# An attention and feed-forward block on one core: late bulk loads, a first batch split on VectorE, a third batch projected in pieces

## The chip, the cores and the metric

One core of a Trainium2 chip runs the whole block. The metric is the device time of one execution in microseconds; lower is better. The kernel before took 357.9 us in the median of three runs (356.8 to 358.0).

## The reference, cut to what matters

x has 16 batches of 256 positions with 128 features. `ga` and `gb` are sign(g) * max(|g|, 0.25).

```python
mod = (silu(c) @ wmod).reshape(16, 6, 1, 128)      # sa, ca, ga, sb, cb, gb
h = layernorm(x) * (1 + ca) + sa
q, k, v = h @ w_q.T, h @ w_k.T, h @ w_v.T          # 16 heads of 8
q, k = rope(q), rope(k)
att = softmax(q @ k.T / sqrt(8))                   # 256 x 256 for each head
x = x + ga * ((att @ v) @ w_o.T)
h = layernorm(x) * (1 + cb) + sb
h = s0 * ([h, -h] @ sign(k0)); h = relu(h) * 2     # 256 -> 512
h = s1 * (h @ sign(k1)); h = relu(h) * 2           # 512 -> 512
x = x + gb * (s2 * (h @ sign(k2)))                 # 512 -> 128
```

## The kernel before, in words

**Work on one batch.** VectorE takes the statistics of x (`measure`), x is normalised into `XH`, TensorE turns it (`turn_x`, L1031), and ScalarE scales it into `HT` (`modulate`). TensorE projects q and k. The first three batches (`early`, `PROLOGUE = 3`) are projected both plain and with their pairs swapped, into banks of their own (`START`, the banks of the later shifted scores), and VectorE multiplies both with the table `ROPE` into `TURNED` (`turn_q` L762, `turn_k` L768). Later batches are projected plain only (`project_qk`), multiplied in one instruction (`turn_qk` L772), and four DMAs on SP's queue exchange the partner rows into `SWAPPED` (`swap` L304).

**Split and stack.** The rotated sum `QK` is split into three bf16 parts so that bf16 products of parts give f32 accuracy: part 1 is the rounded sum, part 2 the rounded rest, part 3 what is left (`QKP`). On GpSimd this is `rotate_and_split` (L393), five operations. The six products of parts are laid side by side in the contraction rows of `ST[b.slot]` by six DMAs of 128 KB (`stack` L284, source line L292): one once part 1 is ready, three once part 2 is, two once part 3 is. For batch 0 two of the six are issued on ScalarE's queue (`share_of_stack` L649). For batch 0 GpSimd makes parts 1 and 2 and VectorE the sum, the rest and part 3 (`sum_parts`, `rest_part`, `third_part`).

**Maxima, then scores again.** Softmax wants each row's maximum. TensorE makes all scores of a batch once for the maxima (`scores_for_max` L1073, two heads a step, eight steps), VectorE reduces them (`maxima` L780), GpSimd splits the maxima into bf16 parts (`split_max` L421, L428 to L434), TensorE turns them (`turn_max` L1098), ScalarE copies them, and SP's queue puts them as further rows into the stack (`max_rows` L294). Then TensorE makes the scores a second time, shifted by the maxima (`shifted_scores` L1086), ScalarE takes the exponentials, and TensorE weighs the values (L1126).

**The loop.** An `iteration(b)` has eight steps of two heads each. It makes the shifted scores of batch b; the maxima of batch b+1 (heads 8 to 15, steps 0 to 3) and b+2 (steps 4 to 7, from step 4 on its stack is needed); the projection of b+3 at step 0, whose product VectorE makes at step 0 and whose split GpSimd makes last in its iteration, behind `split_max(b+1)`; the normalisation of b+4 on GpSimd and `turn_x` of it at step 7; and the tail of b-1 (turn, normalise, project, add). All engines' orders are written out by hand, and semaphores hold them together. SP's queue is one of these orders (`iteration` L320): clear the row of maxima of b+3's slot, swap b+3, write the maxima of b+1, stack b+3. What waits in it holds all that is behind it.

**The prologue.** SP issues all loads first: x in chunks (batches 0, 1, 2 and 3, 4 to 7, 8 to 15; `load_x` L257, L258), the weights, and last the feed-forward's weights U0, U1, U2 (L276 to L278). Then come the stacks of batches 0, 1, 2 and the maxima of batch 0. TensorE projects batches 0, 1, 2 and then starts the first pass of scores for the maxima (`first_pass`): eight steps of batch 0, four of batch 1, with the turn of x of batch 3 in between. VectorE makes eight maxima of batch 0, with the products of batch 2 (L766, L770) after the second and the statistics of batch 4 after the fifth, then four maxima of batch 1. GpSimd splits batches 1 and 2 before the maxima of batch 0, and writes the constants of the values' blocks after them (`constants` L357). Iteration 0 is written out, iterations 1 to 8 are a loop of four bodies run twice, and 9 to 15 are written out again. The feed-forward follows in eight groups.

## Time and profile before

| | us |
|---|---|
| median of three runs | 357.9 |
| lowest, highest | 356.8, 358.0 |
| the profiled execution | 357.69 |
| its span, first to last instruction | 355.9 |

The span and the time of the profiled execution differ by 1.8 us, which lie around the instructions. Times inside the trace count from the start of the span. Engines are PE (TensorE's matmuls; PEld its weight loads), DVE (VectorE), ACT (ScalarE), POOL (GpSimd); SPq and ACTq are the queues on which SP and ScalarE issue DMAs. L12 is line 12 of the kernel. A row of the timeline gives start, duration, engine, line, operation, what is written and read, its shape and count, and in brackets the idle time before it and what ended that. Rows of one kind are merged when they follow each other, and their durations then reach from the first start to the last end.

### The profile page before, as it was taken

The numbers are of one execution on the slowest core, as the hardware profiler recorded it, in microseconds if no ns is written. First come the engines' busy times: TensorE is split into PE (matmuls) and PEld (weight loads), VectorE is DVE, ScalarE is ACT, GpSimd is POOL, SyncE is SP. The second block draws the span as 40 slices with busy tenths as digits, with TensorE's granted clock in tenths as the row PEclk, the third lists the DMA queues.
The fourth block names the chain that finished last, engine by engine and source line by source line (L and its number), as shares of the span: only waits on it lengthen the run. The fifth ranks groups of instructions, "written<-read, shape, count | busy, mean of one in ns | idle before, by whom it ended". The sixth has DMA issues, their size and how long they took to land.

```text
span 355.9 us, 8622 instructions
## 1 busy us (share of the span) xinstructions
PE 320.2 (90%) x2873; PEld 192.5 (54%) x2873; DVE 276.1 (78%) x473; ACT 224.5 (63%) x438; POOL 174.4 (49%) x281
## 2 busy tenths in 40 slices
PE   2854799999999999999999998788999999999995
PEld 2631344454544445444445543333588888888883
DVE  3879889989989989989989889951666775677452
ACT  3250577877778778778778777777544554454442
POOL 4577576775775865865865573223031233023100
PEclk9985799999999999999999999998999999999999
DMA  6964054424423424424424422000000000000000
GB/s 181 292 138 114 22 172 101 117 52 101 107 70 95 111 51 104 111 48 108 110 52 108 108 64 63 7 9 0 2 2 31 0 29 29 29 0 30 29 29 29
DMA packets 39676, 25.43 MB, mean 71 GB/s; under 512 B 4048, under 2 KB 39264, under 8 KB 39520
## 3 DMA queue, kind: packets, MB, share of 16 engines
q1 hardware_dynamic: 39200, 24.80, 26.9%
q10 hardware_dynamic: 448, 0.27, 0.4%
q8 instruction: 16, 0.26, 0.3%
q14 instruction: 12, 0.10, 0.1%
HBM read 5.12 MB, written 2.11 MB: 20 GB/s over the span
## 4 chain that ended last, share of the span: by engine, by line
PE 75%; DVE 10%; ACT 6%; DMA 3%; issue 3%; SPq 1%; POOL 0%; ACTq 0%; DVEq 0%
PE OT L1126 16%; PE S L1094 12%; PE S L1237 8%; PE S L1238 8%; DVE NMAX L785 5%; PE P L1056 4%; PE S L1082 3%; PE P L1157 3%; PE P L1141 3%; PE P L1069 2%; ACT OTS L565 2%; PE S L1227 2%; PE P L1246 2%; PE P L1247 2%; PE S L1228 2%
## 5 line engine op out<-in xcount | busy, mean ns | idle before, releaser
L785 DVE TENSOR_REDUCE NMAX<-S 128x4 f32<-128x1024 f32 x128 | 153.7, 1217 | 17.6 <-PE S L1082 16.7
L560 ACT ACTIVATE PT<-S 128x512 f32<-128x512 f32 x256 | 139.3, 598 | 20.5 <-PE S L1094 18.7
L1094 PE MATMUL S<-ST 64*128 64x256 bf16 x512 | 84.9, 275 | 6.7 <-ACT PT L560 4.5
L1082 PE MATMUL S<-ST 64*128 64x256 bf16 x512 | 83.2, 284 | 8.3 <-DVE NMAX L785 7.4
L1126 PE MATMUL OT<-PT,VS 128*32 128x256 f32 x1024 | 69.4, 389 | 0.0
L898 DVE SCALAR_TENSOR_TENSOR LO<-S,HI 128x512 fp32r<-128x512 f32 x64 | 41.6, 686 | 32.5 <-ACT HI L615 31.7
L1094 PEld LDWEIGHTS S<-ST 64*128 64x128 bf16 x512 | 33.4, 94 | 47.1 <-ACT PT L560 32.3
L615 ACT ACTIVATE HI<-S 128x512 fp32r<-128x512 f32 x60 | 32.8, 605 | 35.5 <-PE S L1238 35.5
L1237 PE MATMUL S<-HI,W 128*128 128x512 f32 x128 | 51.5, 403 | 0.0
L1238 PE MATMUL S<-LO,W 128*128 128x512 f32 x128 | 50.5, 395 | 0.0
L470 POOL TENSOR_TENSOR FHLO<-FH,FHHI 128x512 fp32r<-128x512 f32 x8 | 10.3, 1292 | 66.0 <-DVE FHHI L880 66.0
L1082 PEld LDWEIGHTS S<-ST 64*128 64x128 bf16 x512 | 32.6, 95 | 14.7 <-DVE NMAX L785 11.1
L1126 PEld LDWEIGHTS OT<-PT,VS 128*32 128x32 f32 x1024 | 26.9, 110 | 25.0 <-issue 13.3
L428 POOL TENSOR_TENSOR NPART<-NMAX,NZERO 128x32 bf16<-128x32 f32 x16 | 4.0, 252 | 57.8 <-DVE NMAX L785 57.8
L1237 PEld LDWEIGHTS S<-HI,W 128*128 128x128 f32 x128 | 24.0, 188 | 5.4
L1238 PEld LDWEIGHTS S<-LO,W 128*128 128x128 f32 x128 | 24.1, 188 | 5.3
L418 POOL TENSOR_TENSOR QKP<-QK,QKP 128x512 bf16<-128x512 f32 x16 | 18.6, 1162 | 2.3
L533 ACT ACTIVATE HT<-P,MOD 128x256 f32<-128x256 f32 x16 | 9.0, 564 | 14.3 <-PE P L1040 10.5
L407 POOL TENSOR_TENSOR QKP<-REST,QKP 128x512 bf16<-128x512 f32 x15 | 17.3, 1154 | 1.2
L404 POOL TENSOR_TENSOR REST<-QK,QKP 128x512 f32<-128x512 f32 x15 | 17.4, 1160 | 0.0
L777 DVE TENSOR_TENSOR TURNED<-P,ROPE 128x1024 f32<-128x1024 f32 x13 | 15.9, 1224 | 1.7 <-PE P L1056 0.9
L577 ACT ACTIVATE MROW<-P 128x256 bf16<-128x256 bf16 x16 | 6.1, 383 | 17.0 <-PE P L1108 17.0
(123 smaller groups left out, 458.9 us busy)
## 6 DMA issues: line engine op xcount, KB each, us to landing
ST<-QKP SPq DMA_DIRECT2D x94, 128.0 KB, 2.5
SWAPPED<-TURNED SPq DMA_DIRECT2D x52, 64.0 KB, 2.0
out<-OUT SPq DMA_DIRECT2D x8, 256.0 KB, 2.1
X<-in_x SPq DMA_DIRECT2D x1, 1024.0 KB, 8.9
ST<-MROW SPq DMA_DIRECT2D x16, 64.0 KB, 2.0
GA<-gate_rows SPq DMA_DIRECT2D x1, 1024.0 KB, 4.7
ST<-NOROW SPq DMA_DIRECT2D x12, 64.0 KB, 2.1
ROPE<-in_rope SPq DMA_DIRECT2D x1, 512.0 KB, 5.2
```

Source lines behind the costliest of these rows:

```text
L404: pool.tensor_tensor(REST[:, :, :], QK[:, :, :], QKP[b.pair][:, :, 0, :], ALU.subtract).then_inc(rest_ready, 1)
L407: pool.tensor_tensor(QKP[b.pair][:, :, 2, :], REST[:, :, :], QKP[b.pair][:, :, 1, :], ALU.subtract).then_inc(part3, 1)
L418: pool.tensor_tensor(QKP[b.pair][:, :, 1, :], QK[:, :, :], QKP[b.pair][:, :, 0, :], ALU.subtract).then_inc(part2, 1)
L560: act.activation(PT[:, h % (2 * QUAD), :, :], S2[h % 2][:, :, :], ACT.Exp).then_inc(exp_ready, 1)
L615: act.activation(HI[layer][:, kb, :], layer_bank(g, layer, kb), ACT.Relu).then_inc(hi_ready, 1)
L785: dve.tensor_reduce(NMAX[:, b.pair, :, :, j].rearrange("p t a -> p a t"), S1[j % 2][:, :, :, :], AX.X, ALU.max, negate=True).then_inc(max_ ...
L898: dve.scalar_tensor_tensor(LO[layer][:, kb, :], layer_bank(g, layer, kb), 0.0, HI[layer][:, kb, :].bitcast(f32), ALU.max, ALU.subtract).th ...
L1082: ins = pe.matmul(S1[j % 2][:, a, t, :], rows[:, 0, t * LANES:(t + 1) * LANES], rows[:, 1, :], start=True, stop=True)
L1094: ins = pe.matmul(S2[h % 2][:, t, :], rows[:, 1, t * LANES:(t + 1) * LANES], rows[:, 0, :], start=True, stop=True)
L1126: ins = pe.matmul(OT[BLOCK * c:BLOCK * c + BLOCK, 0 if packed else 1, :], value_block(b.slot, quad, t, c), PT[:, h % (2 * QUAD), t, :], st ...
L1237: pe.matmul(layer_bank(g, 1, f), w, HI[0][:, kb, :], start=(kb == 0), stop=False)
L1238: ins = pe.matmul(layer_bank(g, 1, f), w, LO[0][:, kb, :], start=False, stop=(kb == BLOCKS - 1))
```

## The change

SP keeps the loads that the first three batches need at the front. x of batches 4 to 7 is issued behind batch 0's stack; x of batches 8 to 15 and U0 to U2 behind all of iteration 0's DMAs (`load_late`). The maxima rows of batch 0 come ahead of batch 2's stack. VectorE makes all five operations of batch 0's split (`rotate_and_split_first`), ahead of its products of batch 1. Batch 2 is no longer projected before the first pass: q and k are made in eight matmuls of 128 columns (`project_piece`) between the steps of batch 0's first pass, ScalarE copies both banks into the new tile `RAW`, and GpSimd multiplies the copies with `ROPE` in one operation and splits the result (`turn_copies`, `rotate_and_split`) after `split_max` of batch 0. Batch 3 is normalised on GpSimd, and its turn of x comes after batch 0's first pass. GpSimd writes only the first round of constants before `split_max(0)`. VectorE takes the statistics of batch 4 after the maxima. The loop runs over iterations 2 to 9 and not 1 to 8.

```diff
-FIRST_X = 4
+FIRST_X = 3
+LOOPED = (2, 10)
...
# SP
-            load_x(3)
-            load_x(4)
-            sp.dma_start(U0[:, :, :], k0.rearrange("(s p) n -> p s n", s=2)).then_inc(ffn_loaded, 16)
-            sp.dma_start(U1[:, :, :], k1.rearrange("(s p) n -> p s n", s=BLOCKS)).then_inc(ffn_loaded, 16)
-            sp.dma_start(U2[:, :, :], k2.rearrange("(s p) n -> p s n", s=BLOCKS)).then_inc(ffn_loaded, 16)
+            def load_late():
+                load_x(4)
...
-            for n in range(PROLOGUE):
-                whole_stack(Batch(0, n))
+            whole_stack(Batch(0, 0))
+            load_x(3)
+            whole_stack(Batch(0, 1))
             max_rows(Batch(0, 0))
+            whole_stack(Batch(0, 2))
+            iteration(Batch(0, 0))
+            load_late()
             sp.wait_ge(norow_set, 1)
-            iteration(Batch(0, 0))
+            iteration(Batch(0, 1))
             with sp.Fori(0, 2) as turn:
                 for j in range(RING):
-                    iteration(Batch(turn, 1 + j))
-            for b in range(9, BATCHES):
+                    iteration(Batch(turn, LOOPED[0] + j))
+            for b in range(LOOPED[1], BATCHES):
                 iteration(Batch(0, b))
# GpSimd
+            def turn_copies(b):
+                pool.wait_ge(raw_copied, 2)
+                wait(pool, part1, b.known)
+                pool.tensor_tensor(TURNED[:, :, :], RAW[:, :, :], ROPE[:, :, :], ALU.mult).then_inc(turned_k, 1)
...
-            pool.wait_ge(turned_k, 1)
-            first_part(Batch(0, 0))
-            pool.wait_ge(sum_ready, 1)
-            pool.wait_ge(part1, 1)
-            second_part(Batch(0, 0))
-            deviation(Batch(0, 3))
             rotate_and_split(Batch(0, 1))
+            normalise(Batch(0, 3))
+            constants(0)
+            pool.memset(NOROW[:, :], 0.0).then_inc(norow_set, 1)
+            split_max(Batch(0, 0))
+            turn_copies(Batch(0, 2))
             rotate_and_split(Batch(0, 2))
-            split_max(Batch(0, 0))
-            for r in range(RING):
+            for r in range(1, RING):
                 constants(r)
-            pool.memset(NOROW[:, :], 0.0).then_inc(norow_set, 1)
             iteration(Batch(0, 0))
# ScalarE
             share_of_stack(4, part2)
+            share_of_stack(5, part3)
             copy_v(Batch(0, 1))
             copy_modulation()
-            share_of_stack(5, part3)
             modulate(Batch(0, 2))
             row_ones(2)
+            row_ones(3)
+            for n, (which, ready) in enumerate((("q", q_ready), ("k", k_ready))):
+                act.wait_ge(ready, PROLOGUE)
+                act.activation(RAW[:, n, :], START[which], ACT.Copy).then_inc(raw_copied, 1)
             copy_v(Batch(0, 2))
-            row_ones(3)
             modulate(Batch(0, 3))
# VectorE
+            def rotate_and_split_first(b):
+                halves = TURNED[:, :, 0:SEQ], TURNED[:, :, SEQ:2 * SEQ]
+                parts = QKP[b.pair]
+                dve.wait_ge(turned_k, 1)
+                dve.tensor_tensor(parts[:, :, 0, :], *halves, ALU.add).then_inc(part1, 1)
+                dve.tensor_tensor(QK[:, :, :], *halves, ALU.add).then_inc(sum_ready, 1)
+                dve.wait_ge(part1, 1)
+                dve.wait_ge(sum_ready, 1)
+                dve.tensor_tensor(parts[:, :, 1, :], QK[:, :, :], parts[:, :, 0, :], ALU.subtract).then_inc(part2, 1)
+                dve.tensor_tensor(REST[:, :, :], QK[:, :, :], parts[:, :, 0, :], ALU.subtract).then_inc(rest_ready, 1)
+                dve.wait_ge(rest_ready, 1)
+                dve.wait_ge(part2, 1)
+                dve.tensor_tensor(parts[:, :, 2, :], REST[:, :, :], parts[:, :, 1, :], ALU.subtract).then_inc(part3, 1)
...
             turn_k(first)
-            sum_parts(first)
-            measure(fourth)
-            normalise(third)
-            rest_part(first)
-            third_part(first)
-            dve.wait_ge(eye_loaded, 16)
-            dve.tensor_copy(EYEB[:, :], EYE[:, :]).then_inc(eyeb_set, 1)
+            rotate_and_split_first(first)
             turn_q(second)
             turn_k(second)
-            normalise(fourth)
+            normalise(third)
+            measure(fourth)
             for j in range(STEPS):
                 maxima(first, j)
-                if j == 1:
-                    turn_q(third)
-                    turn_k(third)
-                if j == 4 and DVE_AT["statistics"] > 1:
-                    measure(Batch(0, 4))
+                if j == 0:
+                    dve.wait_ge(eye_loaded, 16)
+                    dve.tensor_copy(EYEB[:, :], EYE[:, :]).then_inc(eyeb_set, 1)
             for j in range(LEAD):
                 maxima(second, j)
-            for n in range(5):
-                dve.wait_ge(x_loaded[n], 16)
+            measure(Batch(0, 4))
             iteration(Batch(0, 0))
+            iteration(Batch(0, 1))
+            dve.wait_ge(x_loaded[4], 16)
# TensorE
+            turn_x(third)
...
-            first_pass(0, range(1, 3))
-            turn_x(Batch(0, PROLOGUE))
-            first_pass(0, range(3, STEPS))
+            for j in range(1, STEPS):
+                first_pass(0, range(j, j + 1))
+                if j <= 2 * TILES:
+                    project_piece(third, "q", WQ, q_ready, turned_q, 2, j - 1)
+                for piece in {5: (0, 1), 6: (2,), 7: (3,)}.get(j, ()):
+                    project_piece(third, "k", WK, k_ready, turned_k, 2, piece)
+            project_v(third)
+            turn_x(fourth)
             first_pass(1, range(0, 2))
-            turn_max(Batch(0, 0))
+            turn_max(first)
             first_pass(1, range(2, LEAD))
+            pe.wait_ge(raw_copied, 2)
             iteration(Batch(0, 0))
             pe.wait_ge(pick_loaded, 16)
             pe.wait_ge(ones_set, RING)
+            iteration(Batch(0, 1))
```

## Rows read from the trace of the kernel before

**Rows 1.** The page: the chain that ended last, by engine.
```profile
PE 75%; DVE 10%; ACT 6%; DMA 3%; issue 3%; SPq 1%; POOL 0%; ACTq 0%; DVEq 0%
```

**Rows 2.** The chain of waits, 0 to 75 us: start, us, what carried it.
```profile
17.57 4.49 DMA ST<-QKP
...
22.57 0.28 DVE NMAX L785
...
34.62 0.25 POOL NPART L434
...
38.90 2.02 PE P L1056 x4
```

**Rows 3.** The timeline of VectorE, 11 to 18 us.
```profile
11.71 0.49 DVE L704 BATCH_NORM_STATS2 BN<-X 128x6 f32<-128x128 f32 x2 [0.83 <-DMA X<-in_x]
...
13.09 0.69 DVE L932 TENSOR_TENSOR QK<-TURNED 128x512 f32<-128x512 f32 x1
...
15.17 1.64 DVE L939 TENSOR_TENSOR REST<-QK,QKP 128x512 f32<-128x512 f32 x1
16.85 0.69 DVE L944 TENSOR_TENSOR QKP<-REST,QKP 128x512 bf16<-128x512 f32 x1
```

**Rows 4.** Windows: PE, PEld, DVE, ACT, POOL busy us, clock, DMA share, GB/s.
```profile
12.00:16.00 4.00, 3.35 (x19) 2.74 (x17) 3.90 (x13) 0.96 (x2) 3.22 (x4) 1.00 1.11 351
16.00:20.00 4.00, 2.43 (x18) 2.06 (x17) 3.97 (x7) 2.32 (x5) 3.07 (x4) 1.00 1.16 215
```

**Rows 5.** The timeline of VectorE, 18 to 38 us.
```profile
18.79 1.55 DVE L721 TENSOR_SCALAR XH<-X,MEANVAR,RSTD 128x128 f32<-128x128 f32 x2
...
29.44 0.47 DVE L704 BATCH_NORM_STATS2 BN<-X 128x6 f32<-128x128 f32 x2
...
30.11 8.18 DVE L785 TENSOR_REDUCE NMAX<-S 128x4 f32<-128x1024 f32 x7
```

**Rows 6.** The timeline of GpSimd, 34 to 61 us.
```profile
34.80 0.72 POOL L359 MEMSET VS<- 128x736 f32 x1
...
39.71 0.61 POOL L384 TENSOR_TENSOR XH<-CENTRED,SCALER 128x256 f32<-128x256 f32 x1
...
47.76 1.27 POOL L391 TENSOR_TENSOR QK<-TURNED,SWAPPED 128x512 f32<-128x512 f32 x1
...
52.75 1.16 POOL L407 TENSOR_TENSOR QKP<-REST,QKP 128x512 bf16<-128x512 f32 x1
...
60.70 1.28 POOL L391 TENSOR_TENSOR QK<-TURNED,SWAPPED 128x512 f32<-128x512 f32 x1
```

**Rows 7.** The timeline of TensorE: step 4 of iteration 0, turn of maxima, step 4 of iteration 2.
```profile
45.57 0.28 PE L1094 MATMUL S<-ST 64*128 64x256 bf16 x1
...
48.47 0.29 PE L1108 MATMUL P<-EYEB,NPART 128*128 128x128 bf16 x2
...
72.30 0.28 PE L1094 MATMUL S<-ST 64*128 64x256 bf16 x1
```

**Rows 8.** The timeline of SP's queue: start, us that the issues took.
```profile
8.40 2.58 SPq L276 DMA_DIRECT2D U<-in_k  x1
...
11.89 1.30 SPq L278 DMA_DIRECT2D U<-in_k  x1
...
50.28 4.99 SPq L292 DMA_DIRECT2D ST<-QKP  x6
...
56.17 2.57 SPq L308 DMA_DIRECT2D SWAPPED<-TURNED  x4
```

**Rows 9.** DMA issues, 0 to 60 us: KB each, median us from issue to landing.
```profile
ST<-QKP SPq DMA_DIRECT2D x22, 128.0 KB, 2.5
X<-in_x SPq DMA_DIRECT2D x1, 1024.0 KB, 8.9
...
SWAPPED<-TURNED SPq DMA_DIRECT2D x8, 64.0 KB, 2.0
...
U<-in_k SPq DMA_DIRECT2D x1, 64.0 KB, 7.1
```

More of the change, by code:

```diff
@@ L125, in adaln_block @@
         SWAPPED = sb("SWAPPED", [LANES, 2, SEQ])
+        RAW = sb("RAW", [LANES, 2, 2 * SEQ])
         QK = sb("QK", [LANES, 2, SEQ])
@@ L495, in _ @@
             pool.wait_ge(ga_loaded, 16)
+            iteration(Batch(0, 1))
             with pool.Fori(0, 2) as turn:
                 for j in range(RING):
-                    iteration(Batch(turn, 1 + j))
-            for b in range(9, 14):
+                    iteration(Batch(turn, LOOPED[0] + j))
+            for b in range(LOOPED[1], 14):
                 iteration(Batch(0, b))
@@ L671, in _ @@
             iteration(Batch(0, 0))
+            iteration(Batch(0, 1))
             with act.Fori(0, 2) as turn:
                 for j in range(RING):
-                    iteration(Batch(turn, 1 + j))
-            for b in range(9, BATCHES):
+                    iteration(Batch(turn, LOOPED[0] + j))
+            for b in range(LOOPED[1], BATCHES):
                 iteration(Batch(0, b))
@@ L1050, in project, with project_piece @@
                 ins.then_inc(ready, 1)
+            def project_piece(b, which, w, ready, free, free_at, piece):
+                if piece == 0:
+                    wait(pe, hT_ready, b.count(1, 1))
+                    wait(pe, free, free_at)
+                bank, s, t = projection_bank(b, which), piece // TILES, piece % TILES
+                at = s * SEQ + t * LANES
+                ins = pe.matmul(bank[:, at:at + LANES], w[:, s, :], HT[:, t * LANES:(t + 1) * LANES], start=True, stop=True)
+                if piece == 2 * TILES - 1:
+                    ins.then_inc(ready, 1)
             def project_qk(b):
@@ L1304, in _ @@
             pe.wait_ge(ones_set, RING)
+            iteration(Batch(0, 1))
             with pe.Fori(0, 2) as turn:
                 for j in range(RING):
-                    iteration(Batch(turn, 1 + j))
-            for b in range(9, BATCHES):
+                    iteration(Batch(turn, LOOPED[0] + j))
+            for b in range(LOOPED[1], BATCHES):
                 iteration(Batch(0, b))
```

53 lines of the change are left out of this document (21 added, 32 removed).

## The prediction

> **What bounds it now.** Over the whole program TensorE carries the chain of waits [rows 1]. The change touches only the prologue and the first iterations, so I read the chain of waits, the timeline and the queue's own rows of the first 75 us. There the chain is not TensorE's. Up to 11.7 us VectorE waits for rows of x, batches 2 and 3, the last 0.83 of it idle [rows 3]; from 17.57 to 22.06 it waits for the last of the six stack DMAs of batch 0; after that VectorE's row maxima carry it, then GpSimd's split of them [rows 2]. I call E the moment at which that split ends: 34.62 + 0.25 = 34.87 us. Everything behind E (turn of the maxima, row DMA, iteration 0) keeps its distance to E, unless something of the change comes in late. So I need how far E moves, and what arrives late after it.
>
> **First split on VectorE.** Today the sum starts at 13.09 on VectorE, GpSimd makes parts 1 and 2, VectorE's rest takes 1.64 us beside GpSimd's work where such an operation otherwise takes 0.69, and part 3 ends at 17.54 [rows 3]. After: five VectorE operations of that kind, with GpSimd waiting for the second batch. Back to back they step by some 0.61 (0.69 less the overlap), plus twice 0.12 for a dependent one: 3.3 us, end 16.4. That is 1.1 us earlier. GpSimd's parts leave its queue and nothing replaces them before 17.7.
>
> **When the first stack lands.** Bulk loads now stand in SP's queue ahead of these DMAs. The last one, on ScalarE's queue, took 4.49 us [rows 2], the usual time is 2.5 [rows 9]. In 16 to 20 us the DMA engines were full at 215 GB/s, while the larger packets before moved at 351 [rows 4]. A stack DMA of 128 KB at 215 GB/s is 0.6 us. The last of the loads (U, 64 KB) was issued at 11.89 and took 7.1, so it landed at 19.0 [rows 8, 9]; five stack DMAs at 0.6 behind that give 22.0, which is the 22.06 seen. After: part 2 is there at 15.1, the first of those five lands at 15.1 + 2.5 = 17.6, the others 0.6 apart: 20.0. Bounds: 16.5 + 2.5 = 19.0 and 16.5 + 4.5 = 21.0; I take 20.0, since the same count reproduces today's landing. The load of batches 4 to 7, now issued behind them at about 17.1, can only touch the last one.
>
> The Trainium skill, "DMA: Bandwidth & Descriptors", section "Queues, rings and completion order", has each DMA engine alternate between the queues that hold work, packet by packet. By that rule ScalarE's DMA never stood behind all of SP's bulk, and the bulk's removal is worth less: the rival "no relief" below, by the rows, prices that.
>
> **Is VectorE free by then?** After 16.4: two turns of the second batch (0.6 each), the third batch's normalisation, 1.55 for its two instructions beside GpSimd, and the fourth's statistics, 0.67 from 29.44 to the next maximum at 30.11 [rows 5]: free at 19.9. First maximum: landing 20.0 plus the 0.5 that lay between 22.06 and 22.57 [rows 2], so 20.5. If the stack came at 19.0 only 0.4 would be won, as VectorE is then the later one.
>
> **The maxima of batch 0.** Eight at 8.18 / 7 = 1.17 [rows 5] are 9.36; the third batch's turns and the statistics of batch 4 no longer stand between them, only a cast of a quarter of the elements of those 0.69, so 0.2. They end at 30.05 (20.5 + 9.36 + 0.2). The split takes 1.25 (34.87 less the third of the seven, 30.11 + 3.5). New E: 31.3. **E moves by 3.6 us.**
>
> **The eight pieces on TensorE.** At the low clock of this stretch four projection records took 2.02 for 512 columns [rows 2], so a piece of 128 columns costs 0.5. Scores take 0.6 of each 1.17, and are made one maximum ahead; even two pieces in one step (1.6) stay within the step's slack of about 0.5 beyond its 1.17. Nothing, as long as VectorE is the slower. Without that cover they would cost 4 us. ScalarE's two RAW copies (0.7 each, the size of a turn) fall where it has nothing else to do until the turned maxima of batch 0; nothing.
>
> **The third batch behind the maxima.** What was done by 32 us, GpSimd now starts after E. The copies' product, 128x1024, is bounded by twice 1.16 and twice 1.27 [rows 6]; I take 2.5, as it comes nearest to the rotated sum, which has the 1.27. The split of the rotated batch is five operations, 47.76 to 53.91 = 6.15 [rows 6]. SP issues the last two stack DMAs, 1.36 after part 3 it is done (55.27 less 53.91), the second lands 3.25 after part 3 [rows 8, 9]. Sum: E + 2.5 + 6.15 + 3.25 = E + 11.9. TensorE wants that stack at step 4 of iteration 0: 45.57 - 34.87 = E + 10.7 [rows 7]. **+1.2 us** (0.9 to 1.6), even if TensorE comes to step 4 earlier. Queued behind this wait: all TensorE work from step 4 on, and so VectorE's maxima of batch 2 and ScalarE's exponentials. VectorE's product of batch 3 needs TURNED back, at E + 2.5 + 2.5 = E + 5.0; today the projection it reads ends at 40.92 = E + 6.05 [rows 2], so that wait is covered. Covered too is TensorE's work between the two batches' maxima (v and the turn of x, 1.5 at the price of a piece): VectorE then stands for some 0.9, but the split needs batch 0 alone.
>
> GpSimd goes on with three rounds of constants and batch 4's normalisation. From 34.80 to 40.32 it made four rounds, a memset of NOROW and that normalisation [rows 6]; a round is 0.8 (the 0.72 and two small ones), the memset some 0.3 by the size of its rows, so 4.4 are left, and the next split of maxima is 1.25: done at E + 14.3 to 14.4. The turn of the maxima stood 2.9 after step 4 (48.47 less 45.57 [rows 7]), so now at E + 14.8: hidden by 0.4. SP is blocked for the third stack until E + 10.0, then four swap DMAs (2.57), the last starting 0.6 before their end and landing 2.0 later [rows 8, 9]: E + 14.0, just in time for E + 14.4.
>
> **The late bulk loads.** They move past iteration 0 on SP: behind batch 3's stack and ahead of batch 4's clearing and swap. Batch 3's split starts at E + 14.4 = 45.7, ends 51.85, SP is through at 53.2. Then x (0.5 to issue) and three U loads: 4.8 us today, 8.40 to 13.19, of which 2.58 for the first [rows 8]; I take 3.2, as the queue is emptier (bounds 2.6 and 4.8). Clearing 0.65, swaps 2.57: the last lands at 61.6. The transfers say the same: 1.05 MB at 351 GB/s and 0.45 MB at 215 [rows 4] are 5.1 us from 55.1, five small DMAs behind them 1.5, so 61.7. GpSimd starts batch 4's split at 61.6 instead of its own time, 60.70 - 34.87 = E + 25.8, plus 1.2: 58.3. The stack lands 9.4 later, at 71.0. TensorE wants it at step 4 of iteration 2: 72.30 - 34.87 = E + 37.4, plus 1.2: 69.9 [rows 6, 7]. **+1.1 us** (0 to 3). Batch 5's split can follow 12.2 us later with a period of 13.4, so the lateness dies out.
>
> **Sum.** 357.7 for the profiled execution (span 355.9 and 1.8 around it), 0.2 below the median of 357.9: 357.7 - 3.6 + 1.2 + 1.1 = 356.4. The loop's other start costs nothing: eight bodies written out and four in a loop that runs twice, as before.
>
> **Rivals.**
> 1. *Late loads free* (26%). The U loads issue quickly and the queue clears before 59. For it: 2.2 us of slack between batch 4's stack (70.1) and its use (72.30) [rows 6, 7]. Against: the swap already lands close to its use. 357.7 - 3.6 + 1.2 = 355.3; with x of batches 2 and 3 earlier (at most by the 0.83 that VectorE waits for it [rows 3]) and the stack at 19.0 (0.4), 354.1.
> 2. *No relief for the first stack* (15%). Its landing stays at 4.5 after issue, as two queues share the engines. For it: at 16 us the DMAs of the stack themselves came on top. First maximum 21.6, E moves by 2.5: 357.5.
> 3. *Slower: the bulk loads hold the swap of batch 4* (13%). The place is SP's queue in iteration 1. If the late x takes the 8.9 us of today from issue [rows 9], it lands at 62.1, the U loads 2.2 after it, swaps 1.5 behind: 65.8. Stack at 75.2 against 69.9: 5.3 instead of 1.1, 360.6. It decides from a swap landing of 62.9 on, where the gain is gone. Against: today's 8.9 had over 1 MB ahead of it.
> 4. The forecast (46%): by its bounds 355.0 to 357.6.
>
> **Numbers.** A measurement here tells about 0.5% (1.8 us) from no change. Under 356.1 lie 18 of the forecast's 46 points and rival 1's 26: faster 0.44. Within: 28 and rival 2's 15: 0.43. Slower: 0.13, rival 3. The range of 353.9 to 358.9 takes in rivals 1 and 2, the bounds of the late terms, and leaves most of rival 3 out. The forecast's own range stands above, as cases on both sides weigh much.
>
> **What would show it.** Right: part 3 of batch 0 ends near 16.4; the first score of batch 0 at 20; no turn among the maxima; the split of maxima ends at 31.3; TensorE waits for a stack DMA at step 4 of iteration 0, about 43; a second wait for a stack near 70; the swap of batch 4 issued only after 57. Wrong: scores later than 21 (rival 2); no wait near 70 (rival 1) or one over 3 us (rival 3); gaps between maxima of over 1.3 us, which the pieces would cause; or a product of the copies on GpSimd far from 2.5 us.

## The result, and the profile after

The changed kernel takes 360.8 us (median of 10 runs) against 357.95 for the kernel before (10 runs on the same chip): ratio 1.0077, 95% interval 1.0054 to 1.0099. The forecast of 356.4 with its range of 353.9 to 358.9 was wrong: it is slower by 0.8%. Two of the ten executions of the changed kernel, at 365.1 and 570.95, were in a slower state; the ratio leaves them out. The profiled execution took 360.31, with a span of 358.5.

The timeline of VectorE in the kernel after, 11 to 33 us:

```profile
15.20 0.69 DVE L957 TENSOR_TENSOR QKP<-REST,QKP 128x512 bf16<-128x512 f32 x1
...
20.28 1.23 DVE L801 TENSOR_REDUCE NMAX<-S 128x4 f32<-128x1024 f32 x1 [1.06 <-PE S L1099]
21.42 0.75 DVE L990 CAST EYEB<-EYE 128x128 bf16<-128x128 f32 x1
22.10 5.74 DVE L801 TENSOR_REDUCE NMAX<-S 128x4 f32<-128x1024 f32 x5
28.28 2.49 DVE L801 TENSOR_REDUCE NMAX<-S 128x4 f32<-128x1024 f32 x2 [0.45 <-PE S L1099]
32.09 1.23 DVE L801 TENSOR_REDUCE NMAX<-S 128x4 f32<-128x1024 f32 x1 [1.32 <-PE S L1099]
```

Part 3 ends at 15.89 (before 17.54 [rows 3]), the first maximum starts at 20.28 (before 22.57 [rows 2]), and the eight end at 30.77. So far it is the forecast with small errors. The chain of waits of the kernel after shows who carries this stretch:

```profile
15.92 3.63 DMA ST<-QKP
...
21.51 0.67 DVE EYEB L990
...
23.37 0.61 PE S L1099 x4
23.98 0.72 PE S L1065 x2
24.70 0.54 PE S L1099 x4
...
26.51 1.15 PE S L1065 x4
```

From 23.37 on it is TensorE: its scores (L1099) and the new pieces (L1065) stand back to back, while in the kernel before VectorE's maxima carried this stretch [rows 5]. The windows of the kernel after have TensorE busy for all 8.00 us from 24 to 32 at a granted clock of 0.50; before it was busy for 4.08 of them, at the same clock.

The split of the maxima ends at 31.84 + 0.24 = 32.08, so E has moved by 2.8 us (34.87 before). Then GpSimd and VectorE meet. First GpSimd, then VectorE, both in the timeline of the kernel after:

```profile
32.04 2.34 POOL L405 TENSOR_TENSOR TURNED<-RAW,ROPE 128x1024 f32<-128x1024 f32 x1
...
40.53 0.73 POOL L367 MEMSET VS<- 128x736 f32 x1
...
42.82 0.16 POOL L369 MEMSET VS<- 128x32 f32 x1
```

```profile
40.67 2.34 DVE L750 TENSOR_SCALAR GATE<-MOD 128x32 f32<-128x32 f32 x1
...
43.07 0.65 DVE L753 TENSOR_TENSOR GATE<-MOD,GATE 128x32 f32<-128x32 f32 x1
...
44.05 0.19 DVE L758 TENSOR_TENSOR MOD<-GATE 128x32 f32<-128x32 f32 x1
```

The kernel before has the same first operation of the gates, in its VectorE timeline, as

```profile
43.21 0.17 DVE L734 TENSOR_SCALAR GATE<-MOD 128x32 f32<-128x32 f32 x1
```

These are six tiny operations on 32 columns (`gates`, at step 1 of iteration 0), which the prediction doesn't name. GpSimd was idle beside them before; its constants were written behind the split of the maxima and done by then [rows 6]. Now the constants stand behind the third batch's split and begin at 40.53, 0.14 ahead of the gates. The gates take 44.24 - 40.67 = 3.57 us instead of 1.01. TensorE waits for them; its timeline in the kernel after:

```profile
44.38 0.37 PE L1182 MATMUL P<-EYE,MOD 128*16 128x128 f32 x1 [2.96 <-DVE MOD L758]
44.69 1.94 PE L1143 MATMUL OT<-PT,VS 128*32 128x256 f32 x16
...
47.52 1.22 PE L1086 MATMUL P<-WV,HT 128*128 128x128 f32 x4
```

Its clock was at 1.00 from 40 to 43 us and fell during this wait. After it TensorE works at the lower of its two clock levels, 1.2 GHz, where the kernel before had 2.4. The windows (us, then busy PE, PEld, DVE, ACT, POOL, granted clock, DMA share, GB/s), after and before:

```profile
44.00:48.00 4.00, 3.62 (x27) 1.61 (x28) 2.80 (x5) 1.07 (x3) 2.13 (x7) 0.50 0.35 77
48.00:52.00 4.00, 3.69 (x38) 1.79 (x37) 2.65 (x5) 2.59 (x7) 3.86 (x4) 0.73 0.58 233
```

```profile
44.00:48.00 4.00, 3.63 (x49) 1.95 (x53) 3.97 (x5) 2.87 (x8) 1.20 (x5) 1.00 0.39 84
```

Counted from E: the turn of the gates stands at E + 12.3 (before E + 9.5), which is 2.8 lost; from it to the turn of batch 1's maxima 6.48 us pass (before 4.10), which is 2.4 lost. The gain of 2.8 at E has become a loss of 2.4. The third stack, which the prediction had in this place, comes at 43.7 = E + 11.7 as forecast, but TensorE is at step 4 only at 46.55 and does not wait for it.

Last, the late loads. SP's queue in the kernel after, and below it GpSimd's next split:

```profile
56.20 0.60 SPq L260 DMA_DIRECT2D X<-in_x  x1
56.84 0.70 SPq L280 DMA_DIRECT2D U<-in_k  x1
...
58.10 0.51 SPq L282 DMA_DIRECT2D U<-in_k  x1
58.70 1.07 SPq L306 DMA_DIRECT2D ST<-NOROW  x1
59.82 2.65 SPq L312 DMA_DIRECT2D SWAPPED<-TURNED  x4
```

```profile
66.11 1.28 POOL L399 TENSOR_TENSOR QK<-TURNED,SWAPPED 128x512 f32<-128x512 f32 x1 [3.23 <-DMA SWAPPED<-TURNED]
```

GpSimd waits 3.23 us for the swap of batch 4, and the chain of waits has a stack DMA of 2.47 us that ends at 75.38. TensorE waits 0.71 us for it at step 4 of iteration 2, which begins at 75.50.

The start of the turn of each batch's maxima (TensorE's matmuls of NPART) makes a ruler through the program. Its shift against the kernel before in us, which I use for every run from here on:

| batch | 0 | 1 | 2 | 3 | 4 | 5 |
|---|---|---|---|---|---|---|
| before, at | 34.92 | 48.47 | 61.80 | 75.27 | 88.73 | 102.19 |
| after | -2.54 | +2.39 | +2.23 | +2.95 | +3.08 | +3.32 |

Most of the loss is made in iteration 0; from batch 1 to batch 5 the shift grows by 0.9. Behind batch 5 it hardly changes up to batch 9, from batch 11 on it stands 0.3 higher, and by the end of the span it has fallen to 2.6.

### The profile page after: what moved, and what is told of

It reads as the page before. It is cut to its first block, busy times and chain, and to the rows that moved or that the text cites. A ratio compares the mean times of both kernels' runs of the same rounds, so it can differ in the third digit from the quotient of the medians.

```text
span 358.5 us, 8628 instructions
## 1 busy us (share of the span) xinstructions
PE 325.2 (91%) x2881; PEld 196.2 (55%) x2881; DVE 277.4 (77%) x471; ACT 226.7 (63%) x440; POOL 174.8 (49%) x282
## 4 chain that ended last, share of the span: by engine, by line
PE 73%; DVE 12%; ACT 5%; issue 4%; DMA 2%; POOL 2%; SPq 0%; ACTq 0%; POOLq 0%; DVEq 0%
PE OT L1143 15%; PE S L1111 10%; PE S L1254 8%; PE S L1255 8%; DVE NMAX L801 6%; PE S L1099 4%; PE P L1073 3%; PE P L1174 3%; PE P L1086 2%; PE S L1244 2%; PE P L1263 2%; PE P L1158 2%; PE P L1264 2%; PE S L1245 2%; ACT HT L545 2%
## 5 line engine op out<-in xcount | busy, mean ns | idle before, releaser
L1099 PE MATMUL S<-ST 64*128 64x256 bf16 x512 | 83.1, 287 | 4.6 <-DVE NMAX L801 3.2
L1111 PEld LDWEIGHTS S<-ST 64*128 64x128 bf16 x512 | 34.0, 95 | 45.3 <-ACT PT L572 32.2
L1099 PEld LDWEIGHTS S<-ST 64*128 64x128 bf16 x512 | 33.1, 96 | 10.7 <-DVE NMAX L801 6.5
L399 POOL TENSOR_TENSOR QK<-TURNED,SWAPPED 128x512 f32<-128x512 f32 x13 | 16.6, 1278 | 10.7 <-DMA SWAPPED<-TURNED 10.5
L432 POOL TENSOR_TENSOR QKP<-QK,QKP 128x512 bf16<-128x512 f32 x15 | 17.4, 1160 | 2.2
```

What stands on the lines that cost most here:

```text
L432: pool.tensor_tensor(QKP[b.pair][:, :, 1, :], QK[:, :, :], QKP[b.pair][:, :, 0, :], ALU.subtract).then_inc(part2, 1)
L1099: ins = pe.matmul(S1[j % 2][:, a, t, :], rows[:, 0, t * LANES:(t + 1) * LANES], rows[:, 1, :], start=True, stop=True)
L1111: ins = pe.matmul(S2[h % 2][:, t, :], rows[:, 1, t * LANES:(t + 1) * LANES], rows[:, 0, :], start=True, stop=True)
```

## The experiments

Every experiment is built from the kernel after unless it says "from before". Those of one group share a chip and the runs of the kernel before; the kernel after isn't among them, so ratios to the kernel before stand beside the times. The before medians were 357.78 (e1, e2, e3, e6), 358.08 (e4, e5, e7, e8), 357.82 (e9 to e12) and 358.31 (e13 to e15); the expectations of later groups build on the results of the earlier ones. A ruler comes from one profiled execution each, a time from the median of 6 to 12.

### e1_gates_early

```diff
-                    if b.known == 0 and s == 1:
-                        gates()
...
+                if j == 6:
+                    gates()
```

> The changed kernel with one edit: VectorE makes the gates (six small instructions) after the seventh maximum of batch 0, where GpSimd is idle from 26.4 to 30.9 us, and not in step 1 of iteration 0, where GpSimd writes constants. Theory G (gates): in the changed kernel the two-per-cycle VectorE instructions L750 and L751 stand behind GpSimd's constants for 2.3 us instead of 0.17, TensorE idles 2.96 us for the gates, its clock falls to 1.2 GHz, and this is most of the 4.9 us by which iteration 0 has grown. Then they take 0.2 us each here, the idle time at the turn of the gates is gone, what is left in iteration 0 is the wait of about 1.2 us for the third stack, and the time is 360.8 - 3.7 = 357.1 us (356.3 to 358.3). Rival S (third stack): the growth of iteration 0 is GpSimd's longer chain to the third stack, and the gates only stand where that wait would stand; then the turn of the maxima of batch 1 stays at 50 to 51 us and the time is 360 or more.

Measured 360.1 us, ratio 1.0086 (1.0060 to 1.0111). The gates are short again, in VectorE's timeline:

```profile
29.62 0.17 DVE L750 TENSOR_SCALAR GATE<-MOD 128x32 f32<-128x32 f32 x1
```

and the ruler shows it at batch 1: -0.7 instead of +2.4. TensorE no longer waits for the gates, and their turn stands at E + 9.5 as before (42.56, with E = 33.07). But the sixteen value matmuls behind it still take 1.93 us, at the low clock. From batch 1 on the kernel slips: 0.0, +1.1, +2.3. GpSimd's timeline says at what:

```profile
64.27 1.27 POOL L399 TENSOR_TENSOR QK<-TURNED,SWAPPED 128x512 f32<-128x512 f32 x1 [3.54 <-DMA SWAPPED<-TURNED]
...
78.53 1.28 POOL L399 TENSOR_TENSOR QK<-TURNED,SWAPPED 128x512 f32<-128x512 f32 x1 [4.42 <-DMA SWAPPED<-TURNED]
```

The expectation on the time missed. What the gates give back in iteration 0, the late loads take in iterations 1 to 3. This cure alone shows nothing in the total.

### e2_constants_early

```diff
-            constants(0)
+            for r in range(RING):
+                constants(r)
...
-            for r in range(1, RING):
-                constants(r)
```

> The changed kernel with one edit: GpSimd writes all four rounds of constants before the split of batch 0's maxima, where it idled for 4.4 us, and none behind the third batch's split. Theory G: the gates now meet the batch 4 normalisation of GpSimd (from about 40.5 us), which has operations with gaps and not a run of memsets, so L750 takes clearly less than 2.3 us, TensorE's wait for the gates shrinks to 1 us or less, and most of the 3.7 us comes back: 357.5 us (356.5 to 359). If any GpSimd work holds these instructions as long as memsets do, L750 still takes 1.5 us or more and the time is 359 to 360.5. Rival S: constants do not stand ahead of the third stack, so nothing changes before it; 360.5.

358.8 us, ratio 1.0037 (1.0014 to 1.0059). The first operation of the gates takes 0.44, the others are as before. Batch 1 stands at -1.2, batch 2 at -1.3; then come swap waits of 4.42 and 3.96 us and the ruler goes to +0.7 and, in a profiled execution of 362.0 that is above the median, +4.1. The same picture as e1 by another way: the length of the gates hangs on GpSimd's work beside them and not on their place in VectorE's order. This cure does show in the total: 2.0 us less than after by the medians, 1.4 by the ratios.

### e3_loads_early

```diff
             whole_stack(Batch(0, 1))
+            load_late()
             max_rows(Batch(0, 0))
...
             iteration(Batch(0, 0))
-            load_late()
```

> The changed kernel with one edit: the late bulk loads (x of batches 8 to 15, U0 to U2) are issued behind batch 1's stack, at about 24.6 us when SP has nothing to issue until 33, and not behind batch 3's stack at 56. Theory L (late loads): they hold the swap of batch 4 (GpSimd waited 3.2 us for it at 66) and then TensorE for its stack at step 4 of iteration 2 (0.7 us), and delay no more; the time falls by 0.7 to 1.3 us, to 359.8. Rival: the swap was late for the iteration's own lateness; nothing changes, 360.8. If the late loads were the main cause of the loss, it falls by 3 us.

359.3 us, ratio 1.0038 (1.0019 to 1.0057): 1.6 less than after. The ruler is flat from batch 1 on: +1.9, +1.8, +1.6, +1.7. No swap is waited for. This prices the late loads in the kernel after at up to 1.5 us. Some 0.5 of it stands at batch 1 already (+1.9 against +2.4), ahead of the late loads; the ruler gives them the 0.9 that after loses behind batch 1.

### e6_memsets_beside_gates

From before: three rounds of constants moved beside the gates, nothing else.

```diff
+                if b.known == 0:
+                    pool.wait_ge(turned_k, 4)
+                    for r in range(1, RING):
+                        constants(r)
...
-            for r in range(RING):
-                constants(r)
+            constants(0)
```

> The kernel before with one edit: GpSimd writes rounds 1 to 3 of the constants in iteration 0, once VectorE's product of batch 3 is there (42.2 us), so that they run beside VectorE's gates (43.2 us), and only round 0 ahead of the iteration. GpSimd idled there for 6.2 us, so nothing else should be late. Theory G: L734 and L735 grow from 0.17 us to about 1.5 (until the memsets end, 44.6), the turn of the gates comes 1.5 us later, and TensorE's clock may fall with it: the kernel gets slower by 1.4 to 3.5 us (359.3 to 361.5). If the gates' long duration has another cause than GpSimd's memsets, they stay at 0.17 us and the time at 357.9.

358.9 us, ratio 1.0034 (1.0018 to 1.0050). Its timeline of VectorE, and of TensorE below:

```profile
43.44 0.55 DVE L737 TENSOR_SCALAR GATE<-MOD 128x32 f32<-128x32 f32 x1
...
44.27 0.53 DVE L742 TENSOR_SCALAR GATE<-GATE 128x32 f32<-128x32 f32 x1
```

```profile
45.20 0.27 PE L1168 MATMUL P<-EYE,MOD 128*16 128x128 f32 x1 [0.88 <-DVE MOD L745]
45.40 1.62 PE L1129 MATMUL OT<-PT,VS 128*32 128x256 f32 x16
```

The mechanism stands alone here: `tensor_scalar` of 32 columns takes 0.55 and 0.53 us instead of 0.17 beside a memset of 0.73, while the reductions of maxima keep their length. Each waits here for the end of one memset, however, not of three rounds: 43.99 against 43.96, 44.80 against 44.77. The turn of the gates comes 0.83 later than before, of which 0.29 were there at E already (35.16 against 34.87). The rest is then more than doubled: the clock is 0.50 from 46 to 48 us and 0.70 from 48 to 50, and batch 1's maxima turn 2.2 later than before.

### e7_gates_and_loads

The edits of e1 and e3 together.

> The changed kernel with two edits: the gates early (as in e1) and the bulk loads behind batch 1's stack (as in e3). e1 alone stood 0.7 us ahead of the kernel before at the turn of batch 1's maxima (47.75 against 48.47) and lost 3 us in the three iterations after it, where GpSimd waits 3.5 to 4.4 us for swaps. Theory L2 (the late loads take back whatever is won before them, as they come at a fixed distance behind batch 3's stack): here nothing is lost after iteration 0, GpSimd waits for no swap, and the time is 357.1 us (356.6 to 357.6), 3.0 less than e1. Rival (the swaps are late because GpSimd's own chain is late, loads or not): GpSimd still waits over 2 us for the swap of batch 4 and the time stays at 359 or more.

358.0 us, ratio 0.9997 (0.9970 to 1.0024). Together they take away the whole loss. The ruler: -1.9, -0.8, 0.0, -0.2, and then near zero. What remains of the prologue's gain is lost in two equal-looking steps, both in the chain of waits:

```profile
42.56 0.31 PE P L1182
42.87 1.87 PE OT L1143 x16
44.73 0.32 PE S L1111
...
48.40 3.62 DMA ST<-MROW
```

The first is TensorE's low clock. The turn of the gates stands at E + 9.5, as before, but the value matmuls take 1.94 (before 1.07), and step 4 begins at 44.67 = E + 11.7 without a wait for the third stack. That stack would have been there at about the same moment (E + 11.6 in e5 below), so each of the two hides the other.

The second is new. These rows of maxima are issued 3.0 us behind the load of GA, the broadcast gates (1024 KB, 4.7 us by the page of after). Their usual time is 2.0. In the kernel after they come 5.05 behind it (46.54 and 51.59 in SP's queue) and take 2.1. The distance alone doesn't decide it, though. In the kernel before they come 2.78 behind the same load and take 2.1 as well, and in e8 below 2.72 behind it and 2.5. SP's queue in the kernel before:

```profile
46.42 0.35 SPq L317 DMA_DIRECT2D GA<-gate_rows  x1
49.20 0.57 SPq L297 DMA_DIRECT2D ST<-MROW  x1
```

### e5_all_three

The edits of e1, e2 and e3 together.

> The changed kernel with three edits: gates early, all constants ahead of the split of batch 0's maxima, bulk loads behind batch 1's stack. e2 stood 1.2 us ahead of the kernel before at the turn of batch 1's maxima. If the constants' only harm was to the gates, they add nothing once the gates are moved: 357.1, as e7. If they also held the iteration through GpSimd's chain (split of batch 1's maxima, split of batch 3), another 0.3 to 0.6 us comes back: 356.6 us. What stays behind the forecast of 356.4 is TensorE's low clock in iteration 0.

358.2 us, ratio 1.0004 (0.9983 to 1.0025). The chain of waits, 43 to 54 us:

```profile
43.12 2.43 DMA ST<-QKP
...
45.59 0.40 PE S L1098 x4
...
49.05 4.43 DMA ST<-MROW
```

Step 4 of iteration 0 stands at E + 11.6 (E = 34.0 here) and waits 0.72 us for the third stack. So the prediction's term of E + 11.9 was there, with TensorE idle for it, once neither the gates nor the low clock covered it: here the value matmuls ran at 2.4 GHz. The rows of maxima take 4.43; TensorE waits 1.86 us for them, and its clock stays at 1.00.

### e8_pieces_left_out

From e5, six of the eight pieces of batch 2's q and k left out.

```diff
-                if j <= 2 * TILES:
-                    project_piece(third, "q", WQ, q_ready, turned_q, 2, j - 1)
-                for piece in {5: (0, 1), 6: (2,), 7: (3,)}.get(j, ()):
-                    project_piece(third, "k", WK, k_ready, turned_k, 2, piece)
+                if j == 4:
+                    wait(pe, hT_ready, 3)
+                    project_piece(third, "q", WQ, q_ready, turned_q, 2, 3)
+                if j == 7:
+                    project_piece(third, "k", WK, k_ready, turned_k, 2, 3)
```

> As e5, but six of the eight pieces of batch 2's projection are left out (its q and k are then mostly what lay in the banks, so batch 2's output is not the reference's). It prices the pieces. At the low clock a piece took 0.6 us, and TensorE and not VectorE set the pace from the fifth maximum on: VectorE stood for 0.45 there. Theory P: the split of batch 0's maxima ends 0.5 to 0.9 us earlier than in e5. On the time two ways: it comes through (0.5 to 0.9 less than e5), or the low share of TensorE in this stretch changes when the clock comes back: with the pieces it rose at about 31 us and fell again before iteration 0, stayed low for 9 us of it; without them, as in the kernel before, it should rise about 3 us into iteration 0, and the time is up to 2 us less than e5.

356.8 us, ratio 0.9960 (0.9936 to 0.9984), 1.4 less than e5 by the medians. VectorE's timeline now has its maxima back to back:

```profile
22.46 1.15 DVE L987 CAST EYEB<-EYE 128x128 bf16<-128x128 f32 x1
23.53 6.87 DVE L800 TENSOR_REDUCE NMAX<-S 128x4 f32<-128x1024 f32 x6
```

So the pieces did make the gap between the maxima. In this profile E stands only 0.2 ahead of e5's, since its first maximum came 0.3 later. The rulers are still close at batch 1 (-0.3 against e5's -0.15) and part at batches 2 and 3 (-0.4, -0.6 against +1.4, +1.3), where the rows of maxima took 2.5 us and not 4.43. That is not TensorE's time for the pieces, and nothing here shows that the pieces cause it. So the 1.4 is what leaving them out gave in the total, and not their price.

### e4_third_as_before

From before: the new first split and order of loads, with the third batch as before.

```diff
-            sum_parts(first)
+            rotate_and_split_first(first)
...
+            turn_q(second)
+            turn_k(second)
             normalise(third)
```

> The kernel before with only two parts of the change: batch 0's split wholly on VectorE, and the bulk loads behind batch 1's stack. The third batch is projected, turned and split as before, no pieces, no copies, gates and constants where they were. Theory: the prologue's gain is real and what is lost comes from the third batch's new place. VectorE is free for the first maximum at about 21.2 us (it normalises batch 3 as well) and the stack lands at 19.5, so everything from there on is 1.3 us earlier (22.57 to 21.2), nothing is lost in iterations 0 to 3, TensorE's clock comes back about 3 us into iteration 0 as before, and the time is 356.5 us (355.9 to 357.2). Rival (the earlier prologue is lost anyway, in the clock or in swaps): 357.5 or more.

360.4 us, ratio 1.0071 (1.0044 to 1.0098). It doesn't tell the parts apart. VectorE normalises batch 2 only at 17.88, behind the split, and its whole projection then stands ahead of the first score:

```profile
20.73 3.78 PE S L1042 x8
...
25.37 0.38 PE S L1075 x4
```

It shows what the pieces are for: VectorE's split of batch 0 delays batch 2, which must then go somewhere else. The clock has a part in it: these eight records took 3.78 us at 1.2 GHz, and 2.0 in the kernel before, whose clock was 1.00 there.

### e9_all_and_gates_load_last, e10_before_gates_load_last

From e5 and from before: the load of GA issued behind the maxima rows and ahead of the stack.

```diff
-                if b.known == 0:
-                    load_gates()
                 if following.exists():
                     max_rows(following)
...
+                if b.known == 0:
+                    load_gates()
```

> As e5, and SP issues the broadcast of the gate rows (GA, 1 MB) behind the maxima rows of batch 1 and not ahead of them. In e5 and e7 those rows took 4.4 and 3.6 us to land, where 2.0 is usual, and TensorE started iteration 1 late; GA had been issued 3 us before. Theory B (broadcast): the rows land after 2.1 us, iteration 1 starts 1.5 to 2.3 us earlier, and the time is 356.4 us (355.8 to 357), below the kernel before by 0.4%. Rival: GpSimd, which waits for GA at the start of iteration 1, or the rows' own queue is late, and it stays within 0.5 us of e5, 358.

> The kernel before with that one edit, as a control of e9. There the rows of batch 1 landed about 2.1 us after issue, and TensorE started iteration 1 at 51.95, 2.75 after the issue at 49.20. Theory B: next to nothing to win, 357.6 (357.2 to 358). If the broadcast held them there too, 0.6 us less.

358.1 us, ratio 1.0001 (0.9978 to 1.0024), and 360.7 us, ratio 1.0075 (1.0033 to 1.0116). The rows of batch 1, now ahead of GA, land in 2.1 and 2.0 us, but theory B's gain in the time doesn't come: the stack of batch 3, which is now behind GA, takes longer. The chains of e9 and e10:

```profile
54.75 4.86 DMA ST<-QKP
...
63.12 3.55 DMA ST<-MROW
```

```profile
55.08 6.86 DMA ST<-QKP
```

In e10 the last DMA of batch 3's stack takes 6.86 us instead of 2.5 [rows 9], issued 4.0 behind GA. The last row of e9 is the maxima of batch 2, 13 us behind GA: such rows can be late without it. From before, the old place ahead of the maxima rows is the better one; from e5 the place makes no difference.

### e12_before_loads_after_stack1, e11_before_loads_late

From before: x of batches 4 to 7 behind stack 0, and the other bulk loads behind stack 1 (e12) or behind iteration 0 (e11). The two differ in nothing but the place of `load_late`.

```diff
             whole_stack(Batch(0, 0))
+            load_x(3)
             whole_stack(Batch(0, 1))
+            load_late()
             whole_stack(Batch(0, 2))
```

> The kernel before with the load order alone: x of batches 4 to 7 behind batch 0's stack, the other bulk loads behind batch 1's stack; batch 0's split, batch 2 and the gates as before. Theory R (relief): the stack of batch 0 lands 1.5 to 2 us sooner after its last issue (4.49 today, 3.6 in the changed kernel) and x of batches 2 and 3 comes 0.8 us sooner; first score at 20.5 us and not 22.1; nothing later is hurt: 356.3 us (355.6 to 357.0). Rival (the won time goes lost in iteration 0 by the clock or by stacks of batch 2 behind the bulk): 357.5 or more.

> The kernel before with the change's whole load order (late bulk loads behind batch 3's stack, iteration 1 written out of the loop) and nothing else. Theory L2: the prologue wins the same 1.5 us as in e12, and the swap of batch 4 then comes 3 to 4.5 us late, which costs iterations 1 to 3 about 2.5 to 3 us: 358.7 us (358 to 360), 2 to 3 more than e12. If late loads only hurt where GpSimd's chain is late already, the time is as e12's.

e12: 358.7 us, ratio 1.0024 (1.0000 to 1.0048). e11: 361.4 us, ratio 1.0116 (1.0082 to 1.0151). The relief that e12 was to show on its own (theory R) isn't there. Its chain of waits:

```profile
13.81 3.76 PE S L1054 x8
...
18.86 4.26 DMA ST<-QKP
```

The last share is issued late, since in this execution the projection of batch 1 ran at 1.2 GHz, and though no bulk but one chunk of x stands behind it, it takes 4.26 (before 4.49). The late place costs 2.7 us more (theory L2 holds): the ruler of e11 is +0.3, +0.5, +0.4 up to batch 2, then +3.9, +4.2. Its chain:

```profile
61.02 5.09 issue
```

where GpSimd is ready at 61.02 and waits for the swap. So the same late loads cost 0.9 to 1.5 in the kernel after, which is late already, and 2.7 in one that is on time.

### e13_all_and_x3_later, e14_before_x3_later_share_first

Of the first stack: x of batches 4 to 7 also moved, behind stack 1; e13 from e5, e14 from before, with the third share issued ahead of ScalarE's copies.

```diff
             whole_stack(Batch(0, 0))
-            load_x(3)
             whole_stack(Batch(0, 1))
+            load_x(3)
+            load_late()
```

> As e5, and x of batches 4 to 7 (0.5 MB) is issued with the other bulk loads behind batch 1's stack and no longer right behind batch 0's. In e5 the last share of batch 0's stack still took 4.5 us to land (3.6 in the changed kernel), where 2.5 is usual. Theory X: it shares the DMA engines with this load, which SP issues 0.6 us after it; then here it lands after 3.0 us or less, the first maximum starts at 19.9 us (VectorE is free then) instead of 21.0, and the time is about 1 us below e5: 357.1 (356.5 to 357.8). Rival Q (the two queues and the six stack DMAs themselves): it still takes 4 us or more, and the time is e5's, 358.2.

> The kernel before with all of the late bulk loads behind batch 1's stack and ScalarE issuing its second share of batch 0's stack ahead of its copy of v. e12 (x of batches 4 to 7 right behind batch 0's stack) came out at 358.7, with the last share landing 4.3 us after an issue that itself was late. Theory X: the share is issued at 17.6 us at the latest, lands after 3 us, the first score is at 20.6, and the time is 356.6 us (356 to 357.3). Rival Q: landing stays at 4 us or more: 357.8 to 358.5.

e13: 357.6 us, ratio 0.9998 (0.9975 to 1.0021). The last share takes 3.61 where e5 had 4.51. But after, e2 and e3 have the chunk of x in e5's place and 3.63 to 3.72, so these 0.9 us lie within what differs from one profile to the next, and an effect of the chunk is not shown. The 1.1 above the usual 2.5 stay without any bulk load beside them. The total stays too; the maxima rows take 4.34 and 3.72. e14: 360.4 us, ratio 1.0059 (1.0039 to 1.0079). Its first score waits not for the stack but for the projection of batch 2 (3.55 us at the low clock, from 18.72), so it says nothing of the landing.

### e15_before_split_on_vector

From before: the five operations of batch 0's split on VectorE, behind batch 2's normalisation; the third share ahead of ScalarE's copies.

```diff
-            sum_parts(first)
-            measure(fourth)
-            normalise(third)
-            rest_part(first)
-            third_part(first)
+            normalise(third)
+            rotate_and_split_first(first)
+            measure(fourth)
```

> The kernel before with batch 0's split wholly on VectorE (behind batch 2's normalisation), loads as before. Part 3 ends at about 17.0 us instead of 17.54 (five operations of 0.61 to 0.69 from 13.7 on), the bulk loads still stand in the queues until 19.0, so the last share lands at about 22 as before: no change that can be measured, 357.8 us (357.2 to 358.5). If the split alone were what hurts the changed kernel, it would be over 359.

358.3 us, ratio 1.0009 (0.9986 to 1.0031): no difference. Part 3 ends 0.6 earlier, and the first score again stands behind batch 2's projection, which took 3.61 us at the low clock here. So this run doesn't tell what the split alone would give at the clock of the kernel before.

## Why the prediction was wrong

**The step that failed** is "GpSimd goes on with three rounds of constants and batch 4's normalisation", which was costed at nothing because it ended in time for the next split of maxima. That sum holds by itself: the normalisation ended at 45.02 = E + 12.9, ahead of the maxima. But the constants had moved beside VectorE's gates, which had an idle GpSimd as their cover and are not in the prediction at all. It asked who waits for GpSimd's results and not who shares something with GpSimd while it works. That cost 2.8 us at the turn of the gates, and from there to the turn of batch 1's maxima TensorE's low clock cost 2.4 more, where the forecast had 1.2 for the third stack. e6 produced both in the kernel before from this edit alone, if smaller (0.5 and 1.4 us). e1 took the 2.8 away and e2 2.1 of it. Of the 2.4 they took away about half: this stretch lasts 5.19 and 5.31 us there, against 6.48 in after and 4.10 in before, since TensorE was at the low clock there from 36 us on, well ahead of the gates. So short gates alone give back about half of the 2.4; why the clock was low there is open.

The Trainium skill, "SBUF — State Buffer", section "Who interferes with whom", says that VectorE and GpSimd share one pair of ports, that `tensor_scalar`, `copy` and `cast` of VectorE can take it, and that whoever issues first holds it for its whole instruction while the other blocks; reductions never contend on trn2. The trace agrees with this in e6, where each operation ended with the memset beside it, in the cast of after and of e8 (0.75 and 1.15 us, ending within 0.1 of the end of GpSimd's operation), and in the maxima, which kept 1.22. It goes beyond it in the kernel after: 2.3 us are three rounds of memsets and not one instruction. Had the prediction read the rule for each VectorE operation that gets a new neighbour, it would have put one memset, some 0.6, on the gates, and missed the larger part still.

**The pieces, "Nothing, as long as VectorE is the slower"**: the condition failed, because the term was mis-sized. A piece was taken at 0.5 from four projection records in 2.02; in the chain of after it takes 0.72 alone and 1.15 in the step with two. With 0.54 for the scores every step is 1.26 or 1.69 against the 1.15 of VectorE's, so TensorE falls a little behind at each, and not at one step of two pieces with slack to spare. In e8, without most of the pieces, the gap between the maxima is gone. The stretch of the maxima took 10.5 instead of 9.56: 0.5 more for the cast than taken (0.68 of the chain, 0.2 forecast) and the gap of 0.45, which is the sign that the prediction had named for the pieces. E moved by 2.8, not 3.6.

**The first stack**: right in time (first maximum 20.28, forecast 20.5), by reasons right only in part, and partly by luck. Of the 2.5 us by which it lands earlier, 1.65 are the earlier issue and 0.86 the shorter flight (3.63 against 4.49). With the bulk out of the way the flight was 3.6 to 3.7 in four profiles (after, e2, e3, e13) and 4.3 to 4.5 in four others (e5, e8, e9, e12), so even the 0.86 isn't sure. It came near 2.5 in none, which speaks for the rival "no relief" as far as the flight goes.

**The third stack**: E + 11.9 forecast, E + 11.7 measured, and waited for in e5 at E + 11.6. In the kernel after it lay hidden behind the gates, in e7 behind the low clock.

**The late loads**: mechanism and place were right. GpSimd's wait for the swap was forecast at 3.3 (61.6 less 58.3) and measured 3.23; the wait near 70 came at 75.4, since all stood later. Their price was taken as 1.1; e3 says 1.6 by the medians and 1.4 by the ratios, the ruler of after 0.9. The rival for "slower" had this mechanism with a landing of 65.8; the last swap was awaited until 66.1, but in a kernel that was already 2.4 late, so it isn't what made it slower.

**What was absent**: the rows of maxima of batch 1, which land 1.5 to 2.4 us late behind GA's load in e1, e5, e7 and e13. They aren't late in e9, where they go ahead of it, so the load has a part in it; it isn't the whole cause, as the kernel before has them as close behind it and on time. With this in it the sum closes for e7: the ruler goes from -1.9 by +1.1 (the low clock, with the third stack ready at about the same moment) and +0.8 (the late rows) to 0.0.

**Left open**: why the gates stood through three rounds in the kernel after (and e3, 2.0 us) and through one memset each in e6; what makes the rows of maxima late behind GA's load in some runs and not in others, and with that most of e8's 1.4; why the last share of the first stack takes 3.6 us with little beside it; why the clock was low in iteration 0 of e1, e2 and e7 ahead of the gates. Between batch 13 and the end of the span, 0.9 to 1.1 us of the shift goes away in ten of the sixteen profiles, and 0.3 at most in the other six (e2, e4, e7, e8, e13, e15); nothing here shows why.

## What to carry to other kernels

When work is moved to an engine's idle time, ask what ran beside that idle time on other engines, and not only who waits for the result: six operations that took 1.0 us together took 3.6. A gain ahead of a stretch with several things just in time is paid out only up to the next one (here the third stack, the rows of maxima, the swap of batch 4), and cures for two losses must be tried together, since one alone can show nothing (e1). A delay just ahead of TensorE costs more than its length when the clock falls behind it (e6), which it doesn't always do (e5).

## What the runs showed of the hardware

- **TensorE's clock fell behind one short wait and not behind a longer one.** In e6 a wait of 0.88 us, where the kernel before had one of 0.41, is followed by a granted clock of 0.50 from 46 to 48 us and 0.70 from 48 to 50; in the kernel after it falls during a wait of 2.96 and is 0.50 over 44 to 48. Sixteen value matmuls take 1.62 and 1.94 us there, against 1.07 in the kernel before. But in e5 a wait of 1.86 us, with TensorE busy for 0.28 of the 2 us from 52 to 54, leaves the clock at 1.00. And in e3 the clock is at 0.50 from 36 us on, ahead of the wait of 2.08 for the gates, so the wait didn't lower it there.
- **The clock of the start isn't the same in each execution.** The q and k projection of batch 1 took 2.0 us in 14 of 17 profiles and 3.8 in e1, e7 and e12, with the same work on TensorE up to there. The projection of batch 2 took 2.0 us in the kernel before and 3.7 in e6, whose prologue is the same up to there. A prologue can't be read from one profile alone.
- **Small DMAs behind a 1 MB load on the same queue can take twice as long, and need not.** The rows of maxima (64 KB, usually 2.0 us) took 3.5 and 3.6 us issued 3.0 us behind GA's load (e1, e7), and 4.4 and 4.3 issued 2.6 to 2.7 behind it (e5, e13). They took 2.1 issued 2.78 behind it in the kernel before, and 2.5 issued 2.72 behind it in e8. A stack DMA issued 4.0 behind it took 6.86 instead of 2.5 (e10). What decides was not found.
